# Routed experts in bf16: one plan reading for both weight transfers into eight homes, and a shorter reading on PE behind gate and up

## The edit

The bf16 layer gets eight homes in place of four. SP reads the plan once for a tile and issues both weight transfers there, under one wait and with one semaphore; PE waits for both ahead of gate and up. The fields are reordered, so that SP reads three values and PE two. PE's step is turned round: its reading stands behind gate and up of the tile before and ahead of the transposed middle. The order of its matmuls is as before.

```diff
-    def __init__(self, routed, total, top, tile, capacity=None, seq_major=False):
+    def __init__(self, routed, total, top, tile, capacity=None, seq_major=False, homes=4):
+        self.homes = homes
...
-LAG = 3
-EXPERT, HOME, OLD_HOME, FRESH = range(4)
+LAG = 4
+EXPERT, FRESH, HOME, OLD_HOME = range(4)
...
-    def read(self, eng, n):
-        row = self.plan[0:1, bass.ds(n, 1), :].rearrange("a n f -> a (n f)")
+    def read(self, eng, n, first, last):
+        row = self.plan[0:1, bass.ds(n, 1), first:last + 1].rearrange("a n f -> a (n f)")
         return self.nc.values_load_multi_w_load_instructions(
...
     def load_of(self, eng, n):
-        fields = self.read(eng, n)
-        return self.within(fields[EXPERT], self.total - 1), self.within(fields[HOME], RING - 1), self.within(fields[FRESH], 1)
+        expert, fresh, home = self.read(eng, n, EXPERT, HOME)
+        return self.within(expert, self.total - 1), self.within(home, self.count - 1), self.within(fresh, 1)
...
     def homes(self, eng, n):
-        fields = self.read(eng, n)
-        return self.within(fields[HOME], RING - 1), self.within(fields[OLD_HOME], RING - 1)
+        home, old_home = self.read(eng, n, HOME, OLD_HOME)
+        return self.within(home, self.count - 1), self.within(old_home, self.count - 1)
...
-            dve.tensor_scalar(column(HOME), order_i[:, :], RING - 1, None, ALU.bitwise_and)
-            then(dve.tensor_scalar(plan[:, LAG:n_t + LAG, OLD_HOME], order_i[:, :], RING - 1, None, ALU.bitwise_and))
+            dve.tensor_scalar(column(HOME), order_i[:, :], r.homes - 1, None, ALU.bitwise_and)
+            then(dve.tensor_scalar(plan[:, LAG:n_t + LAG, OLD_HOME], order_i[:, :], r.homes - 1, None, ALU.bitwise_and))
...
-        wgu, wd = s.sb("wgu", [P, RING, CT, 2 * inner], dtype), s.sb("wd", [IP, RING, IC, DIM], dtype)
+        together, homes = planned is not None and r.homes > RING, r.homes if planned else RING
+        wgu, wd = s.sb("wgu", [P, homes, CT, 2 * inner], dtype), s.sb("wd", [IP, homes, IC, DIM], dtype)
...
                         sp.dma_start(whole(wgu, at), gu_dram[bass.ds(e, 1), :, :].rearrange("e p n -> (e p) n"), cond=fresh)\
                           .then_inc(gu_in[t.j], 16)
+                        if together:
+                            sp.dma_start(whole(wd, at), d_dram[bass.ds(e, 1), :, :].rearrange("e p n -> (e p) n"), cond=fresh)\
+                              .then_inc(gu_in[t.j], 16)
...
                 d = t.back(2)
-                if d.exists(n_t):
+                if not together and d.exists(n_t):
...
-                pe.wait_ge(gu_in[t.j], 16 * (t.q + 1))
+                pe.wait_ge(gu_in[t.j], (32 if together else 16) * (t.q + 1))
...
-                pe.wait_ge(down_in[t.j], 16 * (t.q + 1))
+                if not together:
+                    pe.wait_ge(down_in[t.j], 16 * (t.q + 1))
...
             def step(t, turn, k):
-                ahead, m, d = t.back(-1), t.back(2), t.back(LAG)
+                ahead, m, d = t.back(-1), t.back(3), t.back(LAG)
                 at, d_at = planned.homes(pe, t.n) if planned else (t.j, d.j)
+                if m.exists(n_t):
+                    turn_mid(m)
+                if d.exists(n_t):
+                    down(d, d_at)
                 if ahead.exists(n_t):
                     turn_x(ahead)
                 if t.exists(n_t):
                     gate_up(t, at)
-                if m.exists(n_t):
-                    turn_mid(m)
-                if d.exists(n_t):
-                    down(d, d_at)
-            ring_steps(pe, step, n_t, 3, beside=side is not None)
+            ring_steps(pe, step, n_t, LAG, beside=side is not None)
...
-    r0, r1, r3 = Route(16, 17, 4, P), Route(64, 64, 8, P, seq_major=True), Route(64, 64, 8, 64, capacity=64, seq_major=True)
+    r0, r1, r3 = Route(16, 17, 4, P), Route(64, 64, 8, P, seq_major=True, homes=8), Route(64, 64, 8, 64, capacity=64, seq_major=True)
```

More of the change, by code:

```diff
@@ L398, with __init__ @@
 RING = 4
-LAG = 3
-EXPERT, HOME, OLD_HOME, FRESH = range(4)
+LAG = 4
+EXPERT, FRESH, HOME, OLD_HOME = range(4)
 class Planned:
-    def __init__(self, nc, plan, total):
-        self.nc, self.plan, self.total = nc, plan, total
-    def read(self, eng, n):
-        row = self.plan[0:1, bass.ds(n, 1), :].rearrange("a n f -> a (n f)")
+    def __init__(self, nc, plan, r):
+        self.nc, self.plan, self.total, self.count = nc, plan, r.total, r.homes
+    def read(self, eng, n, first, last):
+        row = self.plan[0:1, bass.ds(n, 1), first:last + 1].rearrange("a n f -> a (n f)")
         return self.nc.values_load_multi_w_load_instructions(
@@ L1929, in sparse @@
             send_stage(nc, f"send{layer}", r, dtype, hT, ident, slot_of, x_rows, beside_send)
-            tiles_stage(nc, f"tiles{layer}", r, dtype, inner, ident_in, x_rows, y_rows, gate_up, down, Planned(nc, plan, r.total), beside)
+            tiles_stage(nc, f"tiles{layer}", r, dtype, inner, ident_in, x_rows, y_rows, gate_up, down, Planned(nc, plan, r), beside)
             return y_rows
```

## What the kernel has to compute

```python
routing_weights = jax.nn.softmax(router_logits, axis=-1)
routing_weights, selected_experts = jax.lax.top_k(routing_weights, TOP_K)
...
sorted_inputs = jnp.take(x2d, token_idx, axis=0).astype(jnp.bfloat16)
...
layer_w0 = jax.lax.ragged_dot(sorted_inputs, gate_k, group_sizes, preferred_element_type=jnp.bfloat16)
layer_w1 = jax.lax.ragged_dot(sorted_inputs, up_k, group_sizes, preferred_element_type=jnp.bfloat16)
intermediate = jax.nn.silu(layer_w0) * layer_w1
expert_out = jax.lax.ragged_dot(intermediate, down_k, group_sizes, preferred_element_type=jnp.bfloat16)
```

## The kernel as it stood

| | |
|---|---|
| median of 3 runs | 3668.68 us (3668.19 to 3684.69) |
| profiled execution | 3665.83 us, its span 3664.3 us |
| PE busy in the span | 1972.2 us (54%) |
| DVE busy in the span | 2367.4 us (65%) |
| first and last reciprocal of the bf16 stage | 2114.1 and 2636.3 us, 192 of them |

### One profiled run, no edit

How to read it: one execution, slowest core, us unless ns; L and a number is a source line. 1 busy time by engine, 2 the same in 40 slices (tenths; PEclk the granted TensorE clock), 3 DMA queues, 4 the chain that set the end, 5 groups by cost and what they waited for, 6 DMA issues and landing times. The chain is left out here.

```text
span 3664.3 us, 45318 instructions
## 1 busy us (share of the span) xinstructions
PE 1972.2 (54%) x8343; PEld 1059.3 (29%) x8360; DVE 2367.4 (65%) x3312; ACT 1063.4 (29%) x1935; POOL 1797.4 (49%) x1938
## 2 busy tenths in 40 slices
PE   0000004159999999951411077777635444439997
PEld 0000002135555555531201033333313222323332
DVE  5686885138888888856575367777767777731211
ACT  0001000024444444410111056666524443421111
POOL 0003551555555555547057356555567777532332
PEclk9999998579999999985655589999956666669998
DMA  8976778444344343226723265455273222119996
GB/s 212 201 173 127 149 149 300 179 169 145 120 151 137 135 157 115 81 93 177 322 101 116 80 192 175 162 159 183 93 193 99 80 56 57 29 46 259 278 263 182
DMA packets 229974, 558.53 MB, mean 152 GB/s; under 512 B 75261, under 2 KB 100478, under 8 KB 222596
## 3 DMA queue, kind: packets, MB, share of 16 engines
q1 hardware_dynamic: 144868, 317.70, 27.4%
q0 software_dynamic: 60976, 187.20, 17.6%
q10 hardware_dynamic: 24048, 52.70, 6.0%
HBM read 636.95 MB, written 289.52 MB: 253 GB/s over the span
## 5 line engine op out<-in xcount | busy, mean ns | idle before, releaser
L1452 PE MATMUL tiles_ps_g<-tiles_wgu,tiles_xgT 128*128 (+1 forms) x2056 | 621.6, 440 | 47.5 <-issue 22.3
L1470 PE MATMUL tiles_ps_y<-tiles_wd,tiles_midT 128*128 (+2 forms) x1222 | 512.4, 536 | 5.8
L1835 POOL TENSOR_TENSOR all_hT<-all_hT 128x512 f32<-128x512 f32 x192 | 327.8, 1717 | 77.9 <-DVE all_hT L1774 70.4
L1452 PEld LDWEIGHTS tiles_ps_g<-tiles_wgu,tiles_xgT 128*128 128x128 f32 (+2 forms) x2056 | 284.0, 145 | 250.0 <-issue 138.8
L1494 ACT ACTIVATE tiles_xgT<-tiles_ps_x 128x512 bf16<-128x512 bf16 (+2 forms) x353 | 196.9, 558 | 428.1 <-PE tiles_ps_x L1440 427.7
L1420 POOL DMA_DIRECT2D l_y_rows<-tiles_y x289 | 164.3, 568 | 315.0 <-DVE tiles_y L1558 295.4
L732 POOL DMA_INDIRECT l_x_rows<-send_rows,send_picked x208 | 213.0, 1024 | 139.4 <-DVE send_picked L700 76.3
L1452 PE MATMUL tiles_ps_u<-tiles_wgu,tiles_xgT 128*128 x776 | 266.1, 486 | 0.0
L1544 DVE RECIPROCAL tiles_den<-tiles_den 128x192 bf16<-128x192 bf16 x192 | 259.8, 1353 | 6.6
L1470 PEld LDWEIGHTS tiles_ps_y<-tiles_wd,tiles_midT 128*128 128x128 f32 (+2 forms) x1222 | 170.6, 151 | 169.8 <-issue 148.7
L1506 ACT ACTIVATE tiles_sil<-tiles_ps_g 128x384 f32<-128x384 f32 (+1 forms) x161 | 68.2, 424 | 509.4 <-PE tiles_ps_u L1452 341.3
(11 more groups left out here) (302 smaller groups left out, 4617.4 us busy)
## 6 DMA issues: line engine op xcount, KB each, us to landing
tiles_wgu<-l_gate_up SPq DMA_DIRECT2D x97, 1536.0 KB
tiles_wd<-l_down SPq DMA_DIRECT2D x97, 768.0 KB
tiles_wgu<-l_gate_up_bf SPq DMA_DIRECT2D x192, 384.0 KB
l_x_rows<-route_zeros SPq DMA_DIRECT2D x24, 2048.0 KB, 29.7
tiles_wgu<-in_l_gate_up SPq DMA_DIRECT2D x64, 768.0 KB
tiles_wd<-l_down_bf SPq DMA_DIRECT2D x192, 192.0 KB
l_gate_up<-unpack_gate_up_out ACTq DMA_DIRECT2D x68, 384.0 KB
tiles_xg<-l_x_rows SPq DMA_DIRECT2D x97, 256.0 KB, 2.7
```

The source lines that it names most:

```text
L1452: last = pe.matmul(ps[b][:, 0:hi - lo], xgT[t.j][:, kt, :], home(wgu, at, kt)[:, lo:hi], start=kt == 0, stop=kt == CT - 1)
L1470: last = pe.matmul(ps_y[t.j % 2][:, :], midT[t.j][:, c, :], home(wd, at, c), start=c == 0, stop=c == IC - 1)
L1835: add = lambda a, b: pool.tensor_tensor(a, a, b, ALU.add).then_inc(self.sums, 1)
```

## Timing with the edit

Run time stayed within half a per cent, up by 0.26%.

The kernel after took 3681.15 us (median of 20 runs, 3676.92 to 3694.17), the kernel before 3672.64 us in its 20 runs beside it. The ratio is 1.0026, 95% interval 1.0016 to 1.0035: slower by about 9.5 us, where 54 us less were forecast.

The account below looks back on a forecast made before the run. SP and PE were taken to pace the bf16 stage together at 2.74 us a tile; 2.46 us after the change saves 0.28 us x 192 = 54 us, giving 3615 us, range 3580 to 3655 us.

Parts of the forecast that it names:

- SP's round was to become 0.5 to 0.8 us shorter: SP's queue, bf16 stage: one plan reading and one wait fewer take 0.5 to 0.8 us off a 2.97 us round.
- PE's gap was to shrink by 0.25 us: PE's idle time before transposing x, bf16 stage: reading two values fewer, elsewhere, saves about 0.25 of 0.53 us a tile.
- SP and PE pace the stage together: bf16 stage: SP's round of 2.97 us and PE with its 0.53 us gap jointly set the 2.74 us a tile.
- The stage was then to meet DVE's 2.19 us of work a tile: bf16 stage: after the relief of SP and PE, DVE's 2.19 us is met; 2.46 us a tile was taken.
- Gate and up also wait for the down weights: Slower way, bf16 stage: about 1.2 us in roughly 64 new-expert tiles gives 3745 us; chance of over 0.5% slower 0.06.
- Nothing in the fp32 stages: Two fp32 stages: nothing measurable expected, because their long matmuls cover the plan reading.

## Afterwards

### Why the prediction was wrong

The main cause: the change made every load of plan values to registers narrower, and the narrower loads are the slower ones here. With all four values loaded again on both engines, and nothing else altered, the kernel took 3634.7 us in place of 3681.2, its bf16 stage (from its first addition on DVE to its last) 479.9 us in place of 531.9. What the change gained by reading the plan once was given back by how it read.

- **SP's round was to become 0.5 to 0.8 us shorter.** This step failed. From the issue of gate and up to that of down, where SP no longer reads, the least time fell from 0.79 to 0.47 us, which prices a load of four values with its bookkeeping at 0.32 us. But the one load left, between the issue of the x rows and that of gate and up, has three values, and the least time there rose from 1.15 to 1.52 us, by 0.37 us. The mean round was 2.74 us before and 2.77 us after. With a load of four in its place SP had time to spare and waited for PE. Even that kernel's least round, 2.05 us, is only 0.37 us below the 2.42 us of before: the term was sized too large for whole rows too. The prediction had read SP's round from a single one of 2.97 us, in which weights were moved.
- **PE's gap was to shrink by 0.25 us, for two values less and a better place.** This step had the wrong sign. The gap, PE's idle time where it reads the plan, grew from 0.54 to 0.77 us a tile. With two values it was 0.77 us behind gate and up and 0.76 us behind down, with four 0.58 and 0.55 us: the narrower load, with the one addition more that its address needs, is worth 0.2 us against the change, the place nothing. The step assumed that the price of a load follows the number of its values; no row of the profile shows the duration of a load, and the kernel before has loads of one width only, so nothing had tested it.
- **SP and PE pace the stage together.** This was not so in the kernel before, and came to be so in the kernel after. Before, SP paced alone: it waited 1.0 us in 400 us, while PE idled up to 0.23 us a tile for want of its input. With SP's two readings made one and PE reading four values behind down as before, PE's gap stayed at 0.55 us and the kernel still took 3621.6 us, 1.3% less. With SP's two loads made three values wide and nothing else changed, the kernel before took 3825.3 us, 4.2% more, its SP round 3.52 us. In the kernel after, a whole row on SP alone or on PE alone brought 8.2 and 5.3 us of the stage, both together 52.0 us.
- **Why the loss is only 9.5 us.** SP's round stayed nearly where it was. PE, which makes a round in 2.49 us with four values everywhere and the reading behind down, came to 2.79 us: 0.22 us of it is the wider gap, and about 0.08 us are longer matmuls (mean 340 ns for 331 in gate and up, 399 for 391 in down, 223 for 219 and 230 for 225 in the transpositions; times 4, 2, 4 and 2 a tile). The granted clock between 2200 and 2600 us was 0.97 and 0.98 in the two and 0.96 before, each with short stretches at the lower level of 1.2 GHz; whether it is the cause of all of the 0.08 us was not tried. So PE used up the time that it had to spare against SP, and came out 0.06 us a tile above the old pace of 2.73 us.
- **The stage was then to meet DVE's 2.19 us of work a tile.** It did not: the forecast of 2.46 us a tile lay between the old pace and that floor, and the kernel after never came near. With four values everywhere and the reading behind down the pace was 2.49 us, and the kernel took 3621.6 us, near the 3615 us forecast. That nearness is luck in part: SP's relief was 0.4 us and PE's gap did not shrink at all, but PE had about 0.23 us of waiting to lose, and then PE and not DVE set the pace.
- **Gate and up also wait for the down weights.** This way to the slower side did not come about: PE idled 4.7 us before gate and up in 400 us of the kernel after, of which 0.2 us is put down to the transfer of down weights, and 25.5 us before the change. SP led PE by 6.4 us on average from the issue of x rows to their transposition, where it had 3.8 us before, so the weights were there. (The prediction's price for it was a little low: 192 KB at its 148 GB/s are 1.3 us, not 1.2.)
- **Nothing in the fp32 stages.** Right as far as the traces tell. From its first to its last gate matmul the fp32 stage with a plan took 812.1 us before and 811.8 us after, and 811.8 to 813.0 us in all eight kernels, whatever the width of their loads. The last one, without a plan, took 343.0 and 347.0 us, and 343 to 358 us in the eight, in no order that follows the edits.

### What to carry to other kernels

Take the loads of registers by an engine that issues transfers for work with a price of its own, and measure that price at the width to be used; fewer values need not be cheaper. Where two engines keep the same pace, relieving one shows nothing: an edit that seems worthless alone has to be tried together with the relief of the other, and a bundled change has to be taken apart before it is thrown away. Here the one reading for both transfers gave nearly 50 us, and the narrower loads beside it hid them.
